# A six-layer local-attention network on one core: tiles with whole weights without token halves, weight loads one per pair, and the last layer norm moved under the last pair

## The chip, the cores and the metric

The kernel runs on one core of a Trainium2 chip. Its engines run side by side, each with a queue of its own that it works through in order, and they wait for each other through semaphores: PE (TensorE, matrix products; PEld is its weight load), DVE (VectorE), ACT (ScalarE), POOL (GpSimd) and SP (SyncE, which here only issues DMAs). The metric is the device time in microseconds (us), median of the runs.

## The reference

Two blocks, each between layer norms and each added to its input. The first, a gated linear attention, is not touched but for what runs beside it. The second is six layers (DEPTH) of attention and feed-forward over x of 2 sequences x 1024 tokens x 128 channels, in float32:

```
def attn_layer(x, Wqkv, qs, ksc, Wo):          # 16 heads of 64, window 32
    q, k, v = split(x @ Wqkv)
    q, k = l2norm(q) * qs, l2norm(k) * ksc     # per head
    q, k = rotary(q) * scale, rotary(k) / scale
    out = local_attention(q, k, v)             # each window of 32 sees itself and the one before
    return out @ Wo
def ffn_layer(x, g, bln, W1, b1, W2, b2):      # hidden 341
    a, gate = split(layernorm(x) * g + bln @ W1 + b1)
    return a * gelu(gate) @ W2 + b2
for i in range(DEPTH):
    x = attn_layer(shift_tokens(x), ...) + x   # half of the channels shifted by one token
    x = ffn_layer(shift_tokens(x), ...) + x
return x_in + layernorm(x)
```

(In the second function the norm's scale and offset come before the product with W1.)

## The kernel before

**Three phases.** `phase_one` computes the first block, `phase_two` the six layers, `phase_three` the last norm and the output. Each is a block of its own with a barrier at its end: no engine enters the next before all have left the last.

**Tiles and pairs.** The work of phase two is cut into tiles of 128 tokens of one sequence. Two tiles at the same position (seq 0 and 1) are a pair; a layer has 8 pairs, and all layers have 48 pairs, 96 tiles. `run` calls `step(a)` once per tile on every engine. It is a software pipeline: step `a` works on keys and queries of tile `a`, on normalised keys of the tile two before (`m`), on scores, softmax and values of the tile three before (`t`), on the output of the tile four before (`o`), and at its second half on the attention sum of the pair two before (`w`) and on the feed-forward part of the pair three before (`f`, `g`). The last steps, after tile 95, only drain. The order on each engine is the order in which `step` is written.

**One tile's keys and queries.** PE projects x by the weights into banks 0 to 3 (`project`). DVE multiplies them by cosines and sines (`turn_keys`, `kq` and `kq_sin`, L1272) and ACT squares them (`sqr`, L1119). POOL adds the two turned parts (`add_turned`, L822 and L823, two instructions each for keys and for queries), adds the squares in halves (`halve_squares`, L828), and later multiplies by the inverse norm (`normalise`, L835, two instructions a call). DVE sums the halves (`ss`, L1446), and after the second tile of a pair runs a chain of 12 small instructions to `inv` (`inverse_norms`, L1280 to L1298). POOL also makes the table of cosines, `turn_tab`, once per pair (L902), from `rope_in`, which a DMA brings. The product of softmax numerators and reciprocals for half a tile, `pn` (L881), is POOL's too.

**Products in three parts.** Most projections split x and the weights into a rounded part and the rest: `x_hi`, `x_lo` (POOL, L874 and L887) and `w_hi` (ACT, L1172), `w_lo` (DVE, `rest_of_weights`, L1383; 6 instructions a layer, two in each of three steps). While a layer's parts are not ready, the layer's first two tiles (three for queries) use whole float32 weights (`whole_weights`, L915). PE nevertheless waits for `x_split`, the semaphore of `x_lo`, for every tile:

```
                    pe.wait_ge(x_split, a.index + 1)
                    weights_ready(a, 0)
```

**Loads.** SP issues all DMAs from one queue: the shift and the halo of the values (`vs<-vn`, L738 and L733) for each tile, `rope_in`, and the weights. `Wqkv` of the next layer goes out in three DMAs of 512 KB behind the layer's first pair.

**The end.** DVE writes the last pair's x into `XS` (L1370, channels 64 to 127 one column to the right, as the shift wants it). Then phase three copies XS to `XU` without the shift, transposes 16 blocks (L1499), takes statistics (L1521, L1525), inverse deviations on POOL (L1508, L1510), normalises (L1531), adds `X1` (L1536) and stores in four DMAs (L1544).

## Time and profile before

| | |
|---|---|
| median of 3 runs | 1771.65 us (1768.33 to 1775.95) |
| the profiled execution, its own time | 1771.65 us |
| its span in the trace | 1769.9 us |
| DVE busy in the span | 1601.3 us (90%) |
| PE busy | 1600.0 us (90%) |
| POOL busy | 1462.8 us (83%) |
| ACT busy | 1202.3 us (68%) |
| phase one, phase two, phase three in the span | 0 to 153.3, 153.3 to 1752.5, 1752.8 to 1769.9 us |

Times in the trace count from the start of the span. A row of the timeline gives the start, the duration, the engine, the line of the kernel, the operation, and the tiles written and read; in brackets stands the idle time just ahead of it and who ended it. A busy PE is not a PE at its peak, since matmuls overlap.

### The profile page before, as it was taken

Reading aid. Unit: us, or ns where it says so; the run is one execution under the profiler, and the core shown is the slowest. Engines: PE = TensorE matmul, PEld = TensorE weight load, DVE = VectorE, ACT = ScalarE, POOL = GpSimd, SP = SyncE. Lnnn points to the kernel's source line nnn. Section 1 sums busy time; section 2 is a strip of 40 time slices with the busy share of each in tenths; the row PEclk is TensorE's granted clock in tenths of the full one; section 3 lists DMA queues with packets and bytes.
Section 4 is the critical chain, followed back from the end, with each engine's and each line's share of the span. In section 5 each row is a group of like instructions: output and inputs, shape, how many; then the busy total and the mean of one; then the engine's idle time right before and its main releaser. Section 6 shows DMA issues by size and latency. Waiting matters only on the chain. (4 is left out here: it accounts for less than half of the span.)

```text
span 1769.9 us, 59538 instructions
## 1 busy us (share of the span) xinstructions
PE 1600.0 (90%) x24668; PEld 1245.8 (70%) x24668; DVE 1601.3 (90%) x2986; ACT 1202.3 (68%) x2198; POOL 1462.8 (83%) x1496
## 2 busy tenths in 40 slices
PE   6863589999999999999999999999999999999984
PEld 2331378887778777788876788877788877788863
DVE  5986799999999999999999999999999999999954
ACT  4012467787777877778787777787787877777761
POOL 2864899898888988899988899898899988989821
PEclk9986899999999999999999999999999999999996
DMA  5000021111131111211111311111311111211110
GB/s 145 0 1 9 13 79 41 29 48 37 46 97 30 44 41 40 80 53 44 41 40 33 100 44 41 29 44 40 89 44 41 44 41 29 67 41 41 38 35 24
DMA packets 48204, 80.73 MB, mean 46 GB/s; under 512 B 13428, under 2 KB 32258, under 8 KB 47810
## 3 DMA queue, kind: packets, MB, share of 16 engines
q1 hardware_dynamic: 47938, 76.94, 15.2%
q8 instruction: 197, 3.23, 0.8%
q14 instruction: 69, 0.57, 0.1%
HBM read 25.80 MB, written 1.05 MB: 15 GB/s over the span
## 5 line engine op out<-in xcount | busy, mean ns | idle before, releaser
L835 POOL TENSOR_TENSOR kq<-kq,inv 128x512 f32<-128x512 f32 x384 | 393.3, 1045 | 8.8 <-DVE inv L1298 8.2
L822 POOL TENSOR_TENSOR kq<-kq,kq_sin 128x512 f32<-128x512 f32 x192 | 245.0, 1276 | 66.9 <-DVE kq_sin L1272 66.9
L1119 ACT ACTIVATE sqr<-PS 128x512 f32<-128x512 f32 x384 | 209.1, 603 | 114.8 <-DVE kq_sin L1272 114.4
L1272 DVE TENSOR_TENSOR kq<-PS,turn_tab 128x1024 f32<-128x1024 f32 x192 | 234.4, 1221 | 35.3 <-PE PS L915 14.9
L823 POOL TENSOR_TENSOR kq<-kq,kq_sin 128x512 f32<-128x512 f32 x192 | 253.9, 1322 | 0.0
L918 PE MATMUL PS<-w_hi,x_hi 128*128 128x512 f32 x492 | 227.8, 463 | 25.4 <-POOL x_lo L887 15.4
L828 POOL TENSOR_TENSOR sqr<-sqr 128x512 f32<-128x512 f32 x192 | 242.1, 1279 | 7.7 <-ACT sqr L1119 7.6
L1161 ACT ACTIVATE pT<-PS 64x512 f32<-64x512 f32 x384 | 227.3, 592 | 10.8 <-PE PS L932 4.7
L1272 DVE TENSOR_TENSOR kq_sin<-PS,turn_tab 128x1024 f32<-128x1024 f32 x192 | 233.0, 1214 | 0.0
L932 PE MATMUL PS<-ident,kq 128*128 128x128 f32 x1536 | 209.3, 274 | 16.2 <-ACT pT L1161 15.2
L1130 ACT ACTIVATE kT<-PS 128x512 f32<-128x512 f32 x192 | 115.2, 600 | 148.9 <-PE PS L932 147.9
L932 PEld LDWEIGHTS PS<-ident,kq 128*128 128x128 f32 x1536 | 177.7, 141 | 52.5 <-issue 35.5
L920 PE MATMUL PS<-w_hi,x_lo 128*128 128x512 f32 x492 | 195.1, 397 | 0.0
L919 PE MATMUL PS<-w_lo,x_hi 128*128 128x512 f32 x492 | 194.4, 395 | 0.0
L990 PE MATMUL PS<-pT,vs 128*64 128x64 f32 x3072 | 189.7, 225 | 0.5 <-issue 0.4
L990 PE MATMUL PS<-pT,vn 128*64 128x64 f32 x3072 | 185.0, 222 | 0.1
L881 POOL TENSOR_TENSOR pn<-ex,er 128x512 f32<-128x512 f32 x96 | 100.1, 1043 | 100.0 <-POOL x_hi L874 48.0
L1087 PE MATMUL PS<-o_T,w_o 128*128 128x256 f32 x768 | 174.0, 380 | 1.5 <-ACT o_T L1124 1.5
L990 PEld LDWEIGHTS PS<-pT,vs 128*64 128x64 f32 x3072 | 156.3, 138 | 25.5 <-issue 25.5
L990 PEld LDWEIGHTS PS<-pT,vn 128*64 128x64 f32 x3072 | 156.8, 138 | 0.3 <-issue 0.3
L1087 PEld LDWEIGHTS PS<-o_T,w_o 128*128 128x128 f32 x768 | 142.0, 190 | 19.4 <-issue 2.0
L963 PEld LDWEIGHTS PS<-kT,q_T 64*32 64x32 f32 x12288 | 128.0, 105 | 38.0 <-issue 37.7
(144 smaller groups left out, 3610.8 us busy)
## 6 DMA issues: line engine op xcount, KB each, us to landing
vs<-vn SPq DMA_DIRECT2D x96, 384.0 KB, 3.8
vs<-vn SPq DMA_DIRECT2D x94, 128.0 KB, 3.5
wkq<-in_Wqkv SPq DMA_DIRECT2D x12, 512.0 KB, 4.7
rope_in<-in_rope SPq DMA_DIRECT2D x48, 128.0 KB, 3.9
w_v<-in_Wqkv SPq DMA_DIRECT2D x6, 512.0 KB, 6.4
w_o<-in_Wo SPq DMA_DIRECT2D x6, 512.0 KB, 5.6
w<-in_W SPq DMA_DIRECT2D x6, 341.0 KB, 4.9
X<-in_x SPq DMA_DIRECT2D x2, 512.0 KB, 4.8
```

The lines of the kernel that those rows point to most:

```text
L822: nc.gpsimd.tensor_tensor(whole[:, :, 0:HALF], whole[:, :, 0:HALF], sines[:, :, HALF:DH], ALU.add)
L823: nc.gpsimd.tensor_tensor(whole[:, :, HALF:DH], whole[:, :, HALF:DH], sines[:, :, 0:HALF], ALU.add).then_inc(done, 1)
L828: nc.gpsimd.tensor_tensor(part[:, :, 0:HALF], part[:, :, 0:HALF], part[:, :, HALF:DH], ALU.add).then_inc(done, 1)
L835: nc.gpsimd.tensor_tensor(part, part, by.unsqueeze(2).to_broadcast([P, 8, DH]), ALU.mult).then_inc(hat, 1)
L918: nc.tensor.matmul(bank(b), hi, w_hi[:, columns], start=True, stop=False)
L920: return nc.tensor.matmul(bank(b), lo, w_hi[:, columns], start=False, stop=True)
L932: return nc.tensor.transpose(dst, src, ident[:, :])
L990: last = nc.tensor.matmul(out[:, :, parity, :], val[:, h * DH:(h + 1) * DH], pT[:, odd, i, h2 % 4, :, :], start=True, stop=True, skip_grou ...
L1087: last = nc.tensor.matmul(bank(WO_BANK)[:, 0:TWO], wo[:, h2, :], oT[:, h2, :, :].rearrange("p b t -> p (b t)"), start=(h2 == 0), stop=(h2 ...
L1119: nc.scalar.activation(sqr[:, 8 * b:8 * b + 8, :].rearrange("p h e -> p (h e)"), bank(b), ACT.Square).then_inc(done, 1)
L1161: last = nc.scalar.activation(pT[rows, half, :, :, wi, :], bank(S_BANK + half)[rows, :].rearrange("p (i g q) -> p i g q", g=4, q=WIN), ACT ...
L1272: return nc.vector.tensor_tensor(dst, src, wide(turn_tab[a.par][:, n, c, :]), ALU.mult)
```

## The change

Five edits:

1. **Entry.** The clearing of `kT`, `xm`, `warm` and `one` and the first `turn_tab` move into phase one's POOL program, ahead of its accumulation loop; the first two `rope_in` DMAs move to the end of phase one's first loads. PE, ACT and DVE no longer wait for `init` on entering; PE does before each mask.
2. **No token halves for whole weights.** For the first two tiles of each layer `x_hi` and `x_lo` are not made, and PE waits for x itself (`x_ready`). In the first steps of the first layer the halves for the next tile are made at the head of POOL's step.
3. **DVE order.** `rest_of_weights` stands ahead of the sum of squares `ss`, not behind it.
4. **Loads.** The three `Wqkv` DMAs of the next layer go out one each behind the third, fourth and fifth pair.
5. **The last norm.** Phase three is gone. In the last layer DVE writes x unshifted, so that `XS` can be transposed as it is. The first 7 of 8 positions are transposed, measured and normalised inside the last steps, with the additions of `X1` for sequence 0 on POOL and for sequence 1 on DVE; the last position follows alone.

```diff
@@ phase one, POOL
             nc.gpsimd.memset(XS[:, :, 0:1], 0.0).then_inc(const_ready, 1)
+            resident["clear"](nc.gpsimd)
+            pool.wait_ge(resident["rope_loaded"][0], 16)
+            resident["turn_table"](nc.gpsimd, 0, 0)
@@ SP
-            def rest_of_layer(base, last):
-                for pair in range(base + 2, base + 2 * last):
+            def rest_of_layer(l):
+                for n in range(2, POS):
+                    pair = l * POS + n
                     pair_of_tiles(pair, pair % 2, pair + 4 < TILES // 2)
+                    if n == 2:
+                        sp.wait_ge(w_split, (l + 1) * W_CHUNKS)
+                        sp.wait_ge(v_done, (l * 2 * POS + 2) * 2)
+                        load_wk(l + 1)
+                    if n == 3:
+                        load_wq(l + 1)
+                    if n == 4:
+                        load_wv(l + 1)
...
+            dst = env["out"].rearrange("b (n t) d -> t b n d", t=P)
+            for part, (n0, n1) in enumerate(PARTS):
+                for b in range(BATCH):
+                    sp.wait_ge(end_summed[b], part + 1)
+                    sp.dma_start(dst[:, b, n0:n1, :], end_z[:, b, n0:n1, :]).then_inc(stored, 16)
@@ POOL, step
+                split = nxt.live and not whole_weights(nxt, 0)
+                if split and not t.live:
+                    round_tokens(nxt)
+                    rest_of_tokens(nxt)
...
-                if a.seq == 1 and ahead.live:
+                if a.seq == 1 and ahead.live and ahead.pair > 0:
...
             run(step)
+            for b in range(BATCH):
+                end_deviations(0, b)
+            end_sum(0)
+            for b in range(BATCH):
+                end_deviations(1, b)
@@ PE
+            def end_turn(part, b):
+                pe.wait_ge(x_ready, POS + LAST_PAIR + part)
+                pe.wait_ge(v_out, 2 * TILES)
+                pe.wait_ge(pt_out, 2 * TILES)
+                for n in range(*PARTS[part]):
+                    last = turn(end_x(b, n), XS[:, b, n * P:(n + 1) * P])
+                last.then_inc(end_turned, 1)
@@ PE, step
-                    pe.wait_ge(x_split, a.index + 1)
+                    if whole_weights(a, 0):
+                        pe.wait_ge(x_ready, x_parts(a))
+                    else:
+                        pe.wait_ge(x_split, splits(a))
...
                     last.then_inc(ln_in, 1)
+                    if f.pair == LAST_PAIR:
+                        end_turn(0, 0)
...
+                    pe.wait_ge(init, INIT)
                     put_mask(t, 0)
...
                     last.then_inc(up_done, 1)
+                    if f.pair == LAST_PAIR:
+                        end_turn(0, 1)
@@ ACT, step
                 if a.seq == 1 and g.live:
+                    if g.pair == LAST_PAIR:
+                        end_normalise(0)
                     act.wait_ge(last_done, g.pair + 1)
@@ DVE, step
+                    if g.pair == LAST_PAIR:
+                        end_offsets(1)
...
                     nc.vector.tensor_reduce(ss[:, a.seq, :], sqr[:, :, 0:HALF], AX_X, ALU.add).then_inc(ss_done, 1)
-                for n, done in enumerate((k_done, q_done, v_done)):
-                    if new_weights(a.index, 2 * n) is not None:
-                        rest_of_weights(new_weights(a.index, 2 * n), range(2 * n, 2 * n + 2), done)
```

In these pieces `PARTS` is positions 0 to 6 and position 7; `end_statistics` (DVE) takes `bn_stats` and `bn_aggr` of a part, `end_deviations` (POOL) the power of minus a half, `end_offsets` (DVE) minus mean times deviation, `end_normalise` (ACT) scale and offset of the 7 blocks of a sequence, `end_sum` the addition of `X1` to 7 blocks, and `end_last` (DVE) normalisation and addition of the last block.

POOL at the entry of phase two, before (L822 and L823 are `add_turned`, L828 `halve_squares`; each row says what it waits for):

```order
L874 TENSOR_TENSOR x_hi<-XS,one 128x128 [waits x_ready,init,small_loaded]
L887 TENSOR_TENSOR x_lo<-XS,x_hi 128x128 [waits x_rounded]
L902 TENSOR_TENSOR turn_tab<-rope_in,scales 128x256 [waits rope_loaded0]
L822 TENSOR_TENSOR kq<-kq,kq_sin 128x16x32 [waits k_turned]
L823 TENSOR_TENSOR kq<-kq,kq_sin 128x16x32
L828 TENSOR_TENSOR sqr<-sqr 128x16x32 [waits k_squared]
L828 TENSOR_TENSOR sqr<-sqr 128x16x32 [waits q_squared]
L874 TENSOR_TENSOR x_hi<-XS,one 128x128 [waits x_ready]
L887 TENSOR_TENSOR x_lo<-XS,x_hi 128x128 [waits x_rounded]
L822 TENSOR_TENSOR kq<-kq,kq_sin 128x16x32 [waits q_turned]
```

And now:

```order
L855 MEMSET vs 32x1024 x2
L868 TENSOR_TENSOR kq<-kq,kq_sin 128x16x32 [waits k_turned,small_loaded]
L869 TENSOR_TENSOR kq<-kq,kq_sin 128x16x32
L874 TENSOR_TENSOR sqr<-sqr 128x16x32 [waits k_squared]
L874 TENSOR_TENSOR sqr<-sqr 128x16x32 [waits q_squared]
L868 TENSOR_TENSOR kq<-kq,kq_sin 128x16x32 [waits q_turned]
L869 TENSOR_TENSOR kq<-kq,kq_sin 128x16x32
L881 TENSOR_TENSOR x_hi<-XS,one 128x128 [waits x_ready]
L886 TENSOR_TENSOR x_lo<-XS,x_hi 128x128 [waits x_rounded]
```

Ahead of the first addition only the clearing of `vs` is left; `x_hi` and `x_lo` of tiles 0 and 1 are gone, and those of tile 2 stand right behind the queries of tile 0.

DVE in the first step of the second layer, before:

```order
L1330 COPY o_T<-PS 128x4x128 [waits pv_done]
L1446 TENSOR_REDUCE ss<-sqr 128x32 [waits norm_chain,q_halved,k_halved]
L1383 TENSOR_TENSOR w_lo<-wkq,w_hi 128x512 [waits w_rounded,k_done]
L1383 TENSOR_TENSOR w_lo<-wkq,w_hi 128x512 [waits w_rounded]
L1272 TENSOR_TENSOR kq<-PS,turn_tab 128x1024 [waits tk_done,k_sum,k_done,tab_ready]
```

And now:

```order
L1423 COPY o_T<-PS 128x4x128 [waits pv_done]
L1508 TENSOR_TENSOR w_lo<-wkq,w_hi 128x512 [waits w_rounded,k_done]
L1508 TENSOR_TENSOR w_lo<-wkq,w_hi 128x512 [waits w_rounded]
L1582 TENSOR_REDUCE ss<-sqr 128x32 [waits norm_chain,q_halved,k_halved]
L1365 TENSOR_TENSOR kq<-PS,turn_tab 128x1024 [waits tk_done,k_sum,k_done,tab_ready]
```

The two subtractions start where the reduction did. The same swap is made in 18 steps in all.

DVE at the end of the program, now (before, the first and the fourth of these rows were followed by phase three):

```order
L1396 SCALAR_TENSOR_TENSOR u<-PS,b_all,ge 85x256 [waits gelu_last_done]
L1440 SCALAR_TENSOR_TENSOR end_shift<-end_mv,end_rstd 128x7 [waits end_moments,end_rstd_ready]
L1495 SCALAR_TENSOR_TENSOR XS<-PS,b_all,xm 64x2x128 [waits v_done,y2_done]
L1495 SCALAR_TENSOR_TENSOR XS<-PS,b_all,xm 64x2x128
L1429 BN_STATS end_stats<-PS 128x6 [waits end_turned]
L1433 BN_AGGR end_mv<-end_stats 128x2 [waits end_chain]
L1429 BN_STATS end_stats<-PS 128x6 [waits end_turned]
L1433 BN_AGGR end_mv<-end_stats 128x2 [waits end_chain]
L1455 TENSOR_TENSOR kq_sin<-kq_sin,X 128x896 [waits end_normed]
L1446 TENSOR_SCALAR kq_sin<-PS,end_mv,end_rstd 128x128 [waits end_rstd_ready]
L1449 TENSOR_TENSOR kq_sin<-kq_sin,X 128x128 [waits last_normed]
```

(`end_z`, the output tile, lies in the memory of `kq_sin` and is named so.) Behind the last write of XS there are now two statistics, one long addition and two short pairs; the second of these pairs is not shown.

## Rows read from the trace of the kernel before

**Rows 1.** Windows: length, busy PE, PEld, DVE, ACT, POOL, PEclk, DMA share, GB/s.
```profile
371.43:402.46 31.03, 30.37 (x509) 24.71 (x508) 29.50 (x56) 25.33 (x47) 28.24 (x30) 1.00 0.14 40
402.46:436.25 33.79, 31.96 (x505) 23.90 (x504) 32.38 (x58) 24.73 (x46) 29.25 (x30) 1.00 0.13 38
469.69:502.96 33.27, 31.28 (x510) 24.82 (x509) 32.40 (x58) 24.06 (x44) 29.23 (x31) 1.00 0.39 116
```

**Rows 2.** Timeline of the entry into phase two, POOL, PE and DVE.
```profile
153.31 0.56 POOL L802 MEMSET kT<- 128x256 f32 x2 [5.04 <-POOLq L202]
156.83 0.45 POOL L887 TENSOR_TENSOR x_lo<-XS,x_hi 128x128 fp32r<-128x128 f32 x1
...
157.54 5.63 PE L915 MATMUL PS<-wkq,XS 128*128 128x512 f32 x8 [6.57 <-POOL x_lo L887]
161.43 1.23 DVE L1272 TENSOR_TENSOR kq<-PS,turn_tab 128x1024 f32<-128x1024 f32 x1 [10.99 <-PE PS L915]
...
163.87 1.27 POOL L822 TENSOR_TENSOR kq<-kq,kq_sin 128x512 f32<-128x512 f32 x1 [5.89 <-DVE kq_sin L1272]
...
166.29 2.48 POOL L828 TENSOR_TENSOR sqr<-sqr 128x512 f32<-128x512 f32 x2
...
169.71 6.39 PE L915 MATMUL PS<-wkq,XS 128*128 128x512 f32 x8 [6.53 <-POOL x_lo L887]
170.01 3.08 DVE L1383 TENSOR_TENSOR w_lo<-wkq,w_hi 128x512 fp32r<-128x512 f32 x2
```

**Rows 3.** Timeline of the next pairs, DVE and POOL.
```profile
182.29 0.23 DVE L1280 TENSOR_SCALAR PS<-ss 128x64 f32<-128x64 f32 x1
...
185.34 1.21 DVE L1272 TENSOR_TENSOR kq<-PS,turn_tab 128x1024 f32<-128x1024 f32 x1
...
184.24 0.73 POOL L902 TENSOR_TENSOR turn_tab<-rope_in,scales 128x256 f32<-128x256 f32 x1
185.50 2.04 POOL L835 TENSOR_TENSOR kq<-kq,inv 128x512 f32<-128x512 f32 x2 [0.52 <-DVE inv L1298]
...
216.72 1.22 DVE L1272 TENSOR_TENSOR kq<-PS,turn_tab 128x1024 f32<-128x1024 f32 x1 [0.97 <-POOL turn_tab L902]
```

**Rows 4.** Timeline of DVE and POOL in the second layer's first step.
```profile
415.92 1.21 DVE L1446 TENSOR_REDUCE ss<-sqr 128x32 f32<-128x1024 f32 x1
417.05 3.28 DVE L1383 TENSOR_TENSOR w_lo<-wkq,w_hi 128x512 fp32r<-128x512 f32 x2
...
414.83 2.04 POOL L835 TENSOR_TENSOR kq<-kq,inv 128x512 f32<-128x512 f32 x2
...
418.06 1.72 POOL L823 TENSOR_TENSOR kq<-kq,kq_sin 128x512 f32<-128x512 f32 x1
```

**Rows 5.** Timeline of the end, all engines.
```profile
1740.34 0.70 POOL L817 TENSOR_TENSOR rstd<-vareps,minus_half 128x2 f32<-128x2 f32 x1
...
1743.29 5.46 PE L946 MATMUL PS<-xnT,w 128*128 128x256 f32 x12 [0.75 <-ACT xnT L1227]
1745.38 0.84 ACT L1168 ACTIVATE ge<-PS,b_all 128x256 f32<-128x256 f32 x2 [2.14 <-PE PS L946]
...
1751.49 0.98 DVE L1370 SCALAR_TENSOR_TENSOR XS<-PS,b_all,xm 64x256 f32<-64x256 f32 x2 [1.72 <-PE PS L1075]
...
1753.55 3.65 PE L1499 MATMUL PS<-ident,XU 128*128 128x128 f32 x16 [2.10 <-DVE XU L1517]
...
1757.01 1.65 DVE L1521 BATCH_NORM_STATS2 stats<-PS 128x6 f32<-128x128 f32 x8
...
1757.46 1.64 POOL L1510 TENSOR_TENSOR rstd<-rstd,minus_half 128x8 f32<-128x8 f32 x1
...
1765.54 1.28 DVE L1536 TENSOR_TENSOR z<-z,X 128x512 f32<-128x512 f32 x2
```

**Rows 6.** A window of the last feed-forward part, columns as in group 1.
```profile
1743.30:1747.00 3.70, 3.70 (x9) 2.91 (x10) 0.00 (x0) 0.84 (x2) 0.00 (x0) 0.50 0.00 0
```

**Rows 7.** POOL's 1024-element additions in phase one: count, min/median/max ns.
```profile
L255 POOL TENSOR_TENSOR oT<-oT,sqg x14: 2336/4267/4273, 51.9 to 109.5; 128x1024 f32<-128x1024 f32 x14
```

More of the change, by code:

```diff
@@ L561, in load_first @@
         small_load(b2_all[:, :], env["b2"].rearrange("l d -> d l"))
+        for pair in range(2):
+            load_rope(sp, pair, pair)
         assert 16 * len(small) == SMALL_LOADED
@@ L677, in whole_weights, with splits, x_parts @@
         return a.index % (2 * POS) < (2, 3, 2)[n]
+    def splits(a):
+        whole = 2
+        return a.index // (2 * POS) * (2 * POS - whole) + max(a.index % (2 * POS) + 1 - whole, 0)
+    def x_parts(a):
+        return 2 + 2 * a.seq if a.pair < POS // 2 else a.pair + 1
     def new_weights(s, at):
@@ L864, in step @@
                     halve_squares(1, q_halved)
-                if nxt.live:
-                    if isinstance(nxt.pair, int) and nxt.pair < POS // 2:
-                        pool.wait_ge(x_ready, 2 + 2 * nxt.seq)
-                    else:
-                        pool.wait_ge(x_ready, nxt.pair + 1)
-                    wait(pool, v_done, (nxt.index - 3) * 2)
-                    whole = tokens((0, P), nxt.seq, nxt.pos)
-                    hi, lo = x_hi[nxt.par][nxt.seq], x_lo[nxt.par][nxt.seq]
-                    nc.gpsimd.tensor_tensor(hi[:, :], whole, one[:, :].to_broadcast([P, P]),
-                                            ALU.mult).then_inc(x_rounded, 1)
-                    pool.wait_ge(x_rounded, nxt.index + 1)
+                if split and t.live:
+                    round_tokens(nxt)
                 if t.live:
@@ L1188, in round_values, with end_normalise @@
                     round_chunk(l, chunk)
+            def end_normalise(b):
+                act.wait_ge(end_shift_ready, b + 1)
+                for n in range(*PARTS[0]):
+                    last = nc.scalar.activation(end_z[:, b, n, :], end_x(b, n), ACT.Identity,
+                                                scale=end_rstd[:, b, n:n + 1], bias=end_shift[:, b, n:n + 1])
+                last.then_inc(end_normed, 1)
             def step(a):
@@ L1369, in add_hidden @@
                     rows = (r, r + 64)
-                    last = nc.vector.scalar_tensor_tensor(tokens(rows, slice(0, 2), g.pos, shift),
+                    place = 0 if g.layer == DEPTH - 1 else shift
+                    last = nc.vector.scalar_tensor_tensor(tokens(rows, slice(0, 2), g.pos, place),
                                                           pair_of(bank(Y2_BANK)[r:r + 64, 0:TWO]),
@@ L1440, in step @@
                     outputs(o, 1)
+                for n, done in enumerate((k_done, q_done, v_done)):
+                    if new_weights(a.index, 2 * n) is not None:
+                        rest_of_weights(new_weights(a.index, 2 * n), range(2 * n, 2 * n + 2), done)
                 if a.live:
```

255 lines of the change are left out of this document (121 added, 134 removed).

## The prediction

> **What bounds the kernel now.** I read the windows by pair first. In the steady part a pair takes 31.03 us, of which DVE is busy 29.50 at full clock; POOL has 28.24 and PE 30.37 (a busy PE includes overlap) [rows 1]. So DVE sets the pace and POOL is close behind. In the first pair of the second layer the same pair takes 33.79, in its third pair 33.27, and DVE has 32.38 and 32.40: the excess of 2.8 and 2.2 is the `w_lo` subtraction, which stands there on DVE (3.28 for two instructions [rows 4]). That comes back three times a layer. The weight loads raise the DMA share to 0.39 in one such pair (0.13 in the other), and the pair is no longer for it [rows 1]. Then the two ends, where no engine is full. At the entry PE does nothing until 157.54, 4.2 us after the first instruction behind the barrier (153.31), and DVE nothing until 161.43 [rows 2]. At the end, from the last write of XS (1751.49 + 0.98 = 1752.47 [rows 5]) to the end of the span at 1769.9, 17.4 us are phase three, one engine at a time.
>
> **The entry.** Before, PE's first product waits for `x_lo`, which stands behind the clearing [rows 2]. After, it needs only x: start at about 153.35, so everything of tile 0 comes 4.2 earlier: DVE's first turn at 157.25, all four by 161.85 (four instructions from 161.43 to 166.05 before), POOL's first addition at 159.7. The moved work (four memsets, a table of 0.73 [rows 3]) falls in phase one behind the small loads, where POOL has nothing to do until DVE brings the first product of the linear attention; that idle time hides it. If that cover were gone it would cost about 2 us.
>
> Then I follow POOL and DVE by their queues. One `add_turned` takes 2.42 (163.87 to 166.29), one call of halving 1.2 each, two 2.48 [rows 2]; `normalise` 2.04, the norm chain 3.05 (182.29 to 185.34), the table 0.73 [rows 3], the sum of squares 1.13 to its follower (415.92 to 417.05 [rows 4]). The pair `x_hi`, `x_lo` takes 0.9.
>
> - `w_lo` now starts at 161.8, beside POOL. Each of its two instructions waits for the POOL instruction that runs and then holds up the next by 0.45 (1.72 for 1.27 [rows 2, 4]). So POOL's additions end at 162.1, its halves at 165.4; sum of squares to 166.6; keys of tile 1 turned from 166.65 (PE's keys of tile 1 no longer wait for `x_lo`, which released them at 169.71 [rows 2]; they wait for the turn and ACT's squares of tile 0's keys, which are not late).
> - POOL: additions 169.0 to 171.45, halves to 173.95. DVE: sum and chain to 178.3. Tile 2 turned from 178.35; before 185.34 [rows 3], so 7.0 earlier.
> - POOL: `normalise` to 180.55, additions of tile 2 to 183.15, halves with two waits for `w_lo` to 186.5, `normalise` to 188.55, additions to 191.0, `normalise` to 193.0, additions of tile 3 to 195.45, halves to 197.95, `x_hi` 0.4, `pn` 1.0, `x_lo` 0.4, `normalise` 2.0, additions 2.4, table 0.7: 204.9. From tile 2 on POOL has no gap.
> - Tile 4 waits for that table, as before at 216.72 (0.97 idle, released by `turn_tab` [rows 3]). It starts at 205.0: **11.7 us earlier**. From here the order of waits is the old one, and the shift stays.
>
> Bounds: only 4.2 if nothing behind tile 0 were released; 12.7 if the POOL chain met no `w_lo`. I take 11.7, since each of its links is a row.
>
> **The starts of layers 2 to 6.** Removing `x_hi` and `x_lo` for two tiles frees 1.7 us of POOL a layer, but DVE is the bound: nothing by itself. What counts is where `w_lo` meets POOL. Before, it is issued at 417.05, waits for the end of an instruction that started at 416.83, runs some 0.55 (half of what the two waits leave of 3.28), and the second waits for L823 (1.72) [rows 4]. After, it is issued where the sum stood, 415.92. In the layer's first step POOL is 0.4 earlier (no `x_lo`): its second `normalise` instruction ends at 416.4, `w_lo` one runs to 417.0, L822 ends at 418.1, `w_lo` two at 418.65. That is 2.75 instead of 3.28: 0.5 saved. In the other two steps `x_lo` stays, the second `normalise` instruction (one every 1.0, so at 415.85 in terms of [rows 4]) starts 0.07 ahead of `w_lo`, which waits all of it: 3.1, some 0.1 saved. Five layers: 5 x 0.5 + 10 x 0.1 = 3.5; before, one of the fifteen was already short, so I take **3.0 us**. The other bound is on both sides: if `w_lo` meets the start of a longer instruction, 0.3 more each (-4.5 in all); if it comes first, see the rivals.
>
> The Trainium skill (SBUF — State Buffer, Who interferes with whom) says that a VectorE instruction with two SBUF inputs and a GpSimd one that reads SBUF exclude each other, and that the one issued first keeps the pair to its end. By that rule `w_lo` costs what is left of POOL's instruction and then its own time; the trace agrees (3.28 us for two, L823 stretched to 1.72 [rows 4]).
>
> The spread of the loads I cost at nothing: DVE has no more idle time where they stand together than elsewhere [rows 1]. In their new place each 512 KB goes ahead of a halo that ACT needs some 12 us later. If that cover failed, a wait of 4 us on ACT would follow in 15 pairs; nothing in the profile is that tight.
>
> **The end.** The transposes of sequence 0 (seven) stand where PE waits for POOL's deviation and DVE's norm: hidden. Those of sequence 1 stand between the `up` products and the last hidden chunk, which is on the path. 16 transposes took 3.65 at half clock [rows 5], so seven take 1.6; that delays gelu, gate and XS by **+1.65**, XS done at 1754.1. DVE's seven statistics (0.21 each [rows 5]) and seven aggregates (no more than as much again) take between 1.5 and 3.0, I take 2.1, nearer the lower end as they read 6 numbers, not 128; they run meanwhile. POOL's power of 7 columns takes 1.5 (0.70 for 2, 1.64 for 8 [rows 5]) and is done at 1753.0, so `end_offsets(1)`, which DVE must pass ahead of the XS write, does not hold it. If it were later, XS would wait for it one for one. ACT's seven normalisations (0.3 each between 0.2 and the 0.42 of 256 columns [rows 5]) are 2.1 from 1746.2, done before the last gelu at 1750.4.
>
> Behind XS: transpose, statistics and aggregates of two blocks, 1.4, to 1755.5; the addition of 896 columns on DVE, 1.12 (512 take 0.64 [rows 5]) and 0.6 for POOL's power in its way, to 1757.2; two last blocks, 0.6 each, the second after a POOL power that the addition has held up, to 1758.65. POOL's own addition of 896 columns takes 2.05 (1024 take 2.34 undisturbed, 4.27 beside DVE [rows 7]) and is done at 1755.1. From the last addition to the end of the span were 3.1 us (1765.54 + 1.28 to 1769.9 [rows 5]); I keep that. End at 1761.7 on the old scale: **8.2 us earlier**. Bounds: with POOL's addition at the disturbed 3.7, its powers wait 1.7 more: 6.5. With PE back at full clock: 11, below.
>
> **Sum.** 11.7 + 3.0 + 8.2 = 22.9 us. The profiled execution took 1771.65, which is also the median: 1771.65 - 22.9 = **1748.8**.
>
> **The rivals.**
> - *`w_lo` comes first.* In ten of fifteen steps it misses the start of a `normalise` instruction by 0.07 us. Does it win, the first subtraction takes 0.55 at once and the second waits for the held-up instruction: about 2.0 instead of 3.1, 1.1 saved each. All ten: 11 more, 1738. Against it: instruction spacing on both engines repeats to 0.02. Chance 0.13. By the skill's rule on the shared pair, named above, it is the issue order alone that decides this.
> - *The clock stays up at the end.* PE falls to half clock in the last feed-forward part (0.50 [rows 6]), after waiting; the twelve products there take 5.46 [rows 5], 2.6 less at full clock. The added transposes shorten the wait. Then the end is 11 earlier: 1746. Chance 0.12.
> - *The entry gives only its head.* DVE or POOL may find another wait behind tile 0 (PE is at half clock there). Then 4.2 to 8 instead of 11.7: 1752 to 1756. For it: PE's queries of tile 3 end only 0.2 before DVE wants them. Against: POOL has no gap in my chain. Chance 0.12.
> - *The moved norm gives nothing and the entry gives half*: same within 0.5%, 1763 to 1771. Chance 0.06.
> - *Slower.* Every mask on PE has one more semaphore to look at, in 96 tiles, ahead of the scores. PE is busy 30.37 of 31.03 [rows 1]. To cancel 22.9 us it would have to cost 0.24 per tile on the path, to be slower by 0.5% 0.33. Instructions with three or five waits follow each other in the rows without such a gap. 0.35 each would give 1782. Chance 0.03.
>
> **How the numbers follow.** The likeliest, 0.54, is the sum with each term within its bounds: 1744 to 1754. The first two rivals reach to 1738, but as a rule partly, so 1741 is low enough; the third reaches 1756, with 1 us for the measurement 1757. That leaves out no more than 0.2. About 0.5% (9 us) is what this measurement tells from no change: faster 0.91, same 0.06, slower 0.03.
>
> **What would show it.** PE's first product of phase two near 153.4; DVE's turns of tiles 1, 2 and 4 near 166.6, 178.4 and 205.0, the last ended by `turn_tab`; steady pairs at 31.03 as before, else the pace of DVE is not what I think; `w_lo` pairs at 2.75 and 3.1; the last write of XS done at 1752.47 - 14.7 + 1.65 = 1739.4, and 7.6 us from it to the end. Wrong would make it: a PE that cannot start at the barrier, a `turn_tab` that is late for another reason than POOL's queue, or an end held by `end_offsets(1)`.

## The result and the profile after

| | before | after |
|---|---|---|
| median, executions beside each other | 1773.16 us (1768.33 to 1775.95, 4) | 1750.84 us (1750.03 to 1754.31, 4) |
| the profiled execution, its own time and span | 1771.65, 1769.9 | 1754.31, 1752.4 |

The ratio is 0.9881, 95% interval 0.9854 to 0.9908: 1.2% faster. Forecast were 1748.8 (1741 to 1757). The profiled execution is the slowest of its four; its span is 17.5 us shorter than that of before. Medians, here and below, leave out three executions in a slow state (2609.39 us of before, 2192.72 of e4, 8405.5 of e7).

The entry, timeline of after; it answers to [rows 2, 3]:

```profile
153.40 6.19 PE L982 MATMUL PS<-wkq,XS 128*128 128x512 f32 x8 [2.15 <-PEq L200]
...
157.28 1.23 DVE L1365 TENSOR_TENSOR kq<-PS,turn_tab 128x1024 f32<-128x1024 f32 x1 [6.58 <-PE PS L982]
...
161.90 2.60 DVE L1508 TENSOR_TENSOR w_lo<-wkq,w_hi 128x512 fp32r<-128x512 f32 x2
166.85 1.22 DVE L1365 TENSOR_TENSOR kq<-PS,turn_tab 128x1024 f32<-128x1024 f32 x1
178.63 1.21 DVE L1365 TENSOR_TENSOR kq<-PS,turn_tab 128x1024 f32<-128x1024 f32 x1
205.25 1.23 DVE L1365 TENSOR_TENSOR kq<-PS,turn_tab 128x1024 f32<-128x1024 f32 x1 [2.11 <-POOL turn_tab L539]
```

The four turns shown are those of tiles 0, 1, 2 and 4. The last starts 11.47 us before that of [rows 3] (216.72), and `turn_tab` still ends its wait.

Windows by pair, after; columns as in [rows 1]: a steady pair, the first of the second layer, and one in the first layer:

```profile
363.10:394.12 31.02, 30.37 (x510) 24.78 (x509) 29.50 (x55) 25.19 (x47) 27.56 (x29) 1.00 0.14 41
394.12:427.35 33.23, 32.01 (x506) 23.89 (x505) 31.81 (x57) 24.88 (x46) 28.40 (x28) 1.00 0.14 38
266.97:299.33 32.36, 30.79 (x512) 25.21 (x511) 29.54 (x55) 23.93 (x44) 28.28 (x31) 1.00 0.19 55
```

The steady pair has kept its length (31.02) and the layer's first pair has come down from 33.79 to 33.23. The third row is new: DVE is busy as in the first row (29.54), yet the pair is 1.34 longer. The timeline of PE and DVE in it says where:

```profile
286.30 1.33 PE L1030 MATMUL PS<-kT,q_T 64*32 64x64 f32 x110
288.72 0.38 PE L1030 MATMUL PS<-kT,q_T 64*32 64x64 f32 x18 [1.09 <-issue]
...
289.16 0.69 DVE L1403 TENSOR_REDUCE mx<-PS 128x8 f32<-128x512 f32 x1 [1.31 <-PE PS L1030]
```

The 128 score products of a tile have no wait among them, and PE stops after 110 for 1.09 us; DVE's maxima wait 1.31 for them. "Issue" means that nothing the profile shows was waited for. I call this a pause. The waits of PE list 19 in the whole span of after, and 6 in that of before (us in total, times, longest). First before, then after:

```profile
PE PS L963 <- issue: 2.8, 6, 0.9
```

```profile
PE PS L1030 <- issue: 9.6, 19, 1.3
```

The end, timeline of after; it answers to [rows 5]:

```profile
1733.56 3.75 PE L1013 MATMUL PS<-xnT,w 128*128 128x256 f32 x8 [0.75 <-ACT xnT L1320]
1737.11 1.70 PE L999 MATMUL PS<-ident,XS 128*128 128x128 f32 x7
1738.60 1.16 PE L1013 MATMUL PS<-xnT,w 128*85 128x256 f32 x4
1741.31 1.48 POOL L902 TENSOR_TENSOR end_rstd<-end_rstd,minus_half 128x7 f32<-128x7 f32 x1
1741.45 1.53 PE L1156 MATMUL PS<-u,w 128*128 128x256 f32 x6 [1.70 <-DVE u L1396]
1742.76 2.07 POOL L908 TENSOR_TENSOR kq_sin<-kq_sin,X 128x896 f32<-128x896 f32 x1
1742.82 2.03 DVE L1440 SCALAR_TENSOR_TENSOR end_shift<-end_mv,end_rstd 128x7 f32<-128x7 f32 x1 [1.51 <-POOL end_rstd L902]
1744.77 0.98 DVE L1495 SCALAR_TENSOR_TENSOR XS<-PS,b_all,xm 64x256 f32<-64x256 f32 x2
```

The write of XS stands behind `end_offsets(1)` (`end_shift`, 7 columns), which waits for POOL's power and then lasts 2.03 us. Its twin for sequence 0 took 0.17. XS is done at 1745.75, and the span ends 6.65 us later (17.4 before).

**The balance of the two profiled spans.** Pairs are measured from the start of one last instruction of the inverse norms (L1298, now L1391) to the next; that of the last pair stands at 1680.90 before and 1672.54 after.

| stretch | before | after | change |
|---|---|---|---|
| to the turn of tile 4 | 216.72 | 205.25 | -11.5 |
| 15 pairs at the starts of layers 2 to 6 | 501.7 | 498.4 | -3.3 |
| the rest up to the last inverse norm | 962.5 | 968.9 | +6.4 |
| from there to the end of the span | 89.0 | 79.9 | -9.1 |

The sum is -17.5. The third row is what the forecast did not have. The last write of XS is done at 1745.75 where the forecast has 1739.4, most of it by this row.

### The profile page after: what moved, and what is told of

The parts are those of the page before. It is cut to its first block, busy times and chain, and to the rows that moved or that the text cites. A ratio compares the mean times of both kernels' runs of the same rounds, so it can differ in the third digit from the quotient of the medians.

```text
span 1752.4 us, 59584 instructions
## 1 busy us (share of the span) xinstructions
PE 1597.5 (91%) x24668; PEld 1244.2 (71%) x24668; DVE 1593.1 (91%) x2969; ACT 1205.6 (69%) x2208; POOL 1458.2 (83%) x1477
## 3 DMA queue, kind: packets, MB, share of 16 engines
q8 instruction: 198, 3.24, 0.8%
## 4 chain that ended last, share of the span: by engine, by line
PE 42%; DVE 19%; POOL 11%; issue 9%; ACT 9%; DVEq 0%; POOLq 0%; ACTq 0%
PE PS L1168 9%; PE PS L999 8%; PE PS L1065 5%; ACT pT L1245 4%; DVE kq_sin L1365 4%; DVE kq L1365 4%; PE PS L1013 3%; POOL kq L868 3%; PE PS L1030 3%; PE PS L985 3%; POOL kq L869 3%; PE PS L987 3%; PE PS L986 3%; PE PS L1156 2%; ACT L1326 2%
## 5 line engine op out<-in xcount | busy, mean ns | idle before, releaser
L868 POOL TENSOR_TENSOR kq<-kq,kq_sin 128x512 f32<-128x512 f32 x192 | 251.8, 1312 | 59.2 <-DVE kq_sin L1365 59.2
L869 POOL TENSOR_TENSOR kq<-kq,kq_sin 128x512 f32<-128x512 f32 x192 | 253.2, 1319 | 0.0
L999 PE MATMUL PS<-ident,kq 128*128 128x128 f32 x1536 | 208.8, 274 | 16.4 <-ACT pT L1245 14.7
L1030 PE MATMUL PS<-kT,q_T 64*32 64x64 f32 x12288 | 147.5, 225 | 9.7 <-issue 9.6
```

Of the source, the lines that this page charges most:

```text
L868: nc.gpsimd.tensor_tensor(whole[:, :, 0:HALF], whole[:, :, 0:HALF], sines[:, :, HALF:DH], ALU.add)
L869: nc.gpsimd.tensor_tensor(whole[:, :, HALF:DH], whole[:, :, HALF:DH], sines[:, :, 0:HALF], ALU.add).then_inc(done, 1)
L999: return nc.tensor.transpose(dst, src, ident[:, :])
L1030: last = nc.tensor.matmul(bank(S_BANK + odd)[WIN * g:WIN * g + WIN, block_at * KEYS:(block_at + 1) * KEYS], qT[rows, h2, WIN * win:WIN * w ...
```

## The experiments

On the pauses there were three theories. A: the spread loads cause them. B: they depend on where an instruction lies in PE's stream, which the added wait changes. C: the added wait itself does it, by standing right ahead of the masks and scores. What decides between them stands below, at the end of e2, e6 and e10 and in e3, e5 and e11. The other question was what each part of the entry and of the end is worth.

"Excess" in the table is the sum over 29 pairs inside the layers (the fourth to the eighth of each, in the first layer from the one at 266.97 on) less 29 times 31.02; "pauses" is the row of waits shown above (the expectations count them in another way and name higher numbers). All medians are of executions beside others of the kernel before.

| kernel | median | span | pauses: us, times | excess |
|---|---|---|---|---|
| before | 1772.4 to 1774.6 | 1769.9 | 2.8, 6 | 1.4 |
| e5, before with the extra wait | 1777.92 | 1773.2 | 6.3, 15 | 5.7 |
| after | 1750.84 | 1752.4 | 9.6, 19 | 7.6 |
| e1, loads together | 1751.77 | 1751.3 | 6.9, 11 | 5.1 |
| e2, 64 products in phase one | 1751.18 | 1745.5 | 5.3, 10 | 3.7 |
| e4, end in another order | 1748.55 | 1745.7 | 5.5, 13 | 4.8 |
| e6, 64 products in phase two | 1751.17 | 1747.7 | 4.0, 10 | 3.0 |
| e10, 40 products in phase two | 1750.54 | 1748.2 | 4.6, 9 | 4.0 |
| e3, extra wait for two tiles only | 1747.45 | 1745.6 | 2.8, 8 | 0.9 |
| e8, as e3, reduction first | 1756.90 | 1755.6 | 4.3, 7 | 1.7 |
| e9, as e3, clearing in phase two | 1748.99 | 1747.7 | 4.7, 12 | 3.8 |
| e11, as e3, the wait behind the scores | 1748.06 | 1745.8 | 4.3, 9 | 3.2 |
| e12 (and e7), as e3 and e4 together | 1746.72 (1747.82) | 1747.5 | 5.1, 8 | 3.1 |

**e1: the loads together again.** The three calls go out behind the first pair, as before the change.

```diff
             def start_of_layer(l):
                 pair_of_tiles(l * POS, 0)
+                if l < DEPTH - 1:
+                    next_weights(l)
...
+            def next_weights(l):
+                sp.wait_ge(w_split, (l + 1) * W_CHUNKS)
+                sp.wait_ge(v_done, (l * 2 * POS + 2) * 2)
+                load_wk(l + 1)
+                load_wq(l + 1)
+                load_wv(l + 1)
```

> The changed kernel with edit 4 undone: the three 512 KB loads of Wqkv go out together again behind the first pair of each layer. In the changed kernel nine pairs hold a pause of PE in the middle of the score products, in which it waits for nothing the profile shows, and each lengthens its pair by 0.5 to 1.5 us, some 7 us together (31.03 is the steady pair). Theory A, the spread loads cause it (they were in flight or just landed when PE paused at 287.6 and 351): the pauses in the third, fifth and later pairs of the first layer go, at least 3 us of the 7, and the span is near 1749. Rival B, the loads have no part in it and only the place of the instruction stream counts: the pauses stay where they are, within 1 us in total, and the span stays near 1752.

Ratio to before 0.9872 (0.9853 to 0.9890), the same as after. The pair at 330.53, 32.57 long in after, is 31.02, but it is short in e2, e4 and e6 too, with the loads spread; of after's other seven long pairs, six stay long (31.28 to 31.93). So theory A falls as the main cause. But the longest pause of all kernels is in this one. Timeline of e1, its weight loads and PE's products, and the window of the pause (columns as in [rows 1]):

```profile
730.19 0.33 SPq L549 DMA_DIRECT2D wkq<-in_Wqkv  x1
730.57 0.43 SPq L552 DMA_DIRECT2D wkq<-in_Wqkv  x1
731.04 0.43 SPq L555 DMA_DIRECT2D w_v<-in_Wqkv  x1
731.52 0.43 SPq L558 DMA_DIRECT2D w_o<-in_Wo  x1
...
733.45 1.19 PE L1032 MATMUL PS<-kT,q_T 64*32 64x64 f32 x98
738.36 0.68 PE L1032 MATMUL PS<-kT,q_T 64*32 64x64 f32 x30 [3.72 <-issue]
```

```profile
734.50:738.30 3.80, 0.14 (x14) 0.00 (x0) 2.49 (x3) 3.16 (x6) 3.34 (x4) 0.77 0.95 299
```

PE stands still while the DMA engines are 0.95 busy with the four loads. They were so before that too, with PE at work. The window 2 us ahead of the pause, then queue q8, which brings PE's instructions (see below), in the window 728.4:736.8; in 728.4:735.7 the list has q1 alone:

```profile
732.00:733.00 1.00, 1.00 (x6) 0.63 (x5) 1.00 (x2) 0.32 (x1) 1.00 (x2) 1.00 0.97 365
```

```profile
q1 hardware_dynamic: 1235, 2.23, 79.7%
q8 instruction: 1, 0.02, 0.7%
```

No packet of instructions began from 728.4 to 735.7; one began at 735.79 and PE went on at 738.36. This pair and the next took 35.26 and 32.93 (33.10 and 31.01 in after), 4.1 us.

**e2, e6 and e10: the same work at another place of PE's instruction stream.** Tiny products of ident by one of its columns are added where PE waits anyway: 64 in phase one, 64 ahead of the keys of tile 1, and 40 there.

```diff
@@ e6 (e10 has 40 for 64; e2 has 64 at PE's start in phase one, in bank(7))
+                    if a.index == 1:
+                        for _ in range(64):
+                            nc.tensor.matmul(bank(4)[0:1, 0:1], ident[:, 0:1], ident[:, 0:1], start=True, stop=True)
                     for j in range(2):
                         project(a, j, j).then_inc(k_done, 1)
```

> The changed kernel with 64 products of one row by one column put ahead of PE's first transposes in phase one, where PE waits for data; nothing later is changed, but each later PE instruction stands 64 products later in its stream. Theory B, the pauses come from where the refills of PE's instruction stream fall: other pairs show the pauses, and their sum changes by more than 2 us either way. Theory A, only the loads matter: the same pairs pause by the same amounts, within 0.2 us each, and the span is 1752 plus at most 1 for the head.

> The changed kernel with 64 tiny products put into phase two, ahead of the keys of tile 1, where PE waits for x anyway. The same 64 in phase one moved nothing: pauses stayed behind product 97 to 99 of 128. Theory B2 (what counts is where an instruction lies in the stream of phase two): each later product stands 128 instructions later, so the pauses leave products 97 to 99 and their places change in nearly every pair; their sum may go either way by some 3 us. Rival (the place in the pair decides, for instance the 97th product itself, or what else runs then): pauses stay behind products 97 to 99 in the same pairs.

> The changed kernel with 40 instead of 64 tiny products ahead of the keys of tile 1. With 64 (128 instructions with their weight loads) the pauses stayed behind product 97 to 99 of the scores, whether the 64 stood in phase one or in phase two. Theory B3 (the stream is refilled in pieces of which 128 instructions are a multiple, so 64 products could not show a shift): with 40 products the pauses leave products 97 to 99 and come 40 products earlier, behind 57 to 59. Rival (the place in the pair decides, not the place in the stream): they stay behind 97 to 99.

Ratios 0.9867 (0.9849 to 0.9885), 0.9874 (0.9858 to 0.9889) and 0.9882 (0.9867 to 0.9896). With 64 products in either phase the long pairs are the same ones as in after (but for the pair at 330.53), and where a pause stays it keeps its place; the lengths differ, and there are 10 pauses in each for 19. One place, weight loads of the scores, first in after, then in e6:

```profile
1520.58 1.01 PEld L1030 LDWEIGHTS PS<-kT,q_T 64*32 64x32 f32 x97 [0.24 <-issue]
1522.29 0.29 PEld L1030 LDWEIGHTS PS<-kT,q_T 64*32 64x32 f32 x31 [0.70 <-issue]
```

```profile
1516.38 1.01 PEld L1030 LDWEIGHTS PS<-kT,q_T 64*32 64x32 f32 x97 [0.24 <-issue]
1517.83 0.29 PEld L1030 LDWEIGHTS PS<-kT,q_T 64*32 64x32 f32 x31 [0.44 <-issue]
```

With 40 the long pairs are others: in after those at 618, 1035 to 1099 and 1516, in e10 those at 775 to 839, 1256 and 1573 to 1605, about five pairs later in the first two groups and two in the last, and pauses still come behind the 97th product or later as a rule, not behind the 57th. So theory B3 was right that the place in the stream counts and wrong in where in the pair it shows. Its arithmetic was mine and off by two; the pages of after, e6 and e10 give it (instructions in all, then the queue that brings them):

```profile
span 1752.4 us, 59584 instructions
...
q8 instruction: 198, 3.24, 0.8%
q14 instruction: 69, 0.57, 0.1%
```

```profile
span 1747.7 us, 59840 instructions
```

```profile
span 1748.2 us, 59744 instructions
```

The columns of a queue are packets, MB and share. 3.81 MB for 59584 instructions are 64 bytes each, and a packet of the first queue holds 3.24 MB / 198 = 16.4 KB, 256 instructions. The 64 products are 256 instructions, exactly one packet, and so can move nothing against the packets; the 40 are 160.

**The pauses and PE's packets of instructions.** The trace ties the two together. PE's products, weight loads and waits are 50684 of the rows of after, at 64 bytes 3.24 MB, just what q8 brings; q14 has the other engines' 8900. Number PE's rows in order of time: all 137 pauses of the 13 profiles (the counts of the table) end at a row whose number is 193 or 194 more than a multiple of 256. So each stands at a boundary of packets. The one at row 256k + 193 ends 2.2 to 3.0 us after the start of the k-th q8 packet, and at none of the 2558 such boundaries of these profiles did PE go on sooner than 2.16 us after that start. A pause is PE waiting for its next 256 instructions.

In the scores a boundary costs most where PE has just run through most of a packet quickly. The 128 products of a tile's scores, 256 instructions, take 1.27 us when nothing holds them. In 67 to 71 of a kernel's 96 tiles no boundary stands behind product 96, and they take 1.27 to 1.32 on average; in the other 25 to 29 tiles 1.47 to 1.73.

**e3, e5 and e11: the extra wait.** e3 takes it away but for tiles 0 and 1; e5 puts it into the kernel before; e11 is e3 with the wait in every tile behind the scores.

```diff
@@ e3, on after
-                    pe.wait_ge(init, INIT)
+                    if t.index < 2:
+                        pe.wait_ge(init, INIT)
                     put_mask(t, 0)
@@ e5, on before
+                    pe.wait_ge(init, INIT)
                     put_mask(t, 0)
@@ e11, on e3
                 if t.live:
+                    pe.wait_ge(init, INIT)
                     probabilities(t, 0)
```

> The changed kernel, but PE looks at the semaphore of the clearing ahead of the masks of tiles 0 and 1 only, not in all 96 tiles. If the extra wait costs time in each step (rival 'slower' of the prediction), up to 0.02 us a tile or 2 us in all is won in steady pairs (31.03 becomes shorter). If it is hidden, steady pairs stay at 31.03. If waits stand as entries of PE's instruction stream, the pauses also move to other pairs (theory B); if not, every pair repeats within 0.1 us (theory A or no entry of its own).

> The kernel before, with one line added: PE looks at the semaphore of the clearing ahead of the masks of every tile, as the changed kernel does. It has long been reached. Theory B (each such wait is one more entry in PE's instruction stream and moves where the stream is refilled): pauses inside the score products go from 15 with 6.2 us to 25 or more with over 11 us, and the span grows by 2 to 7 us from 1769.9, with the longer pairs after products 97 to 99 of 128. Rival (the pauses in the changed kernel come from its other edits): within 1 us of 1769.9, and the pauses stay at the 15 places where the kernel before has them.

> The changed kernel with the clearing looked at ahead of the masks for tiles 0 and 1 only (12 pauses inside the scores, span 1745.6), and the same satisfied wait put back in every tile, but behind the scores, ahead of the transposes of the softmax numerators. Theory B (an entry more per tile in PE's stream, wherever it stands): pauses come back, 25 or more with over 10 us, steady pairs of the first, fourth and sixth layers are longer by 3 us or more in all. Theory C (a wait right ahead of the masks and scores stops PE from running ahead): no more than 15 pauses, span within 1 us of 1745.6.

Ratios to before: e3 0.9853 (0.9837 to 0.9868), e5 1.0027 (1.0017 to 1.0037), e11 0.9865 (0.9850 to 0.9879). The wait alone makes the kernel before 4.0 us slower by the medians (1777.92 to 1773.88), with pauses of 6.3 for 2.8 us. Of the changed kernel and its variants, the six with it ahead of the masks have medians from 1748.55 to 1751.77, the four without (e3, e7, e9, e12) from 1746.72 to 1748.99: 1750.7 and 1747.7 on average, 3 us apart. By the ratios to before, 0.9865 to 0.9882 and 0.9851 to 0.9868, it is 3 us too, and the two groups just touch. The steady pair is 31.02 in both: the wait costs nothing by itself, only through pauses. e11, with as many waits at another place, is at 1748.06 (0.9865) with 9 pauses. The ratio falls where the two groups touch, and 9 pauses are no fewer than in e2, e6 and e10 (10, 10 and 9), which have the wait ahead of the masks: e11 does not speak for theory C. Nor would one profile settle it: e12 has e3's order on PE, and its excess is 3.1 where e3's is 0.9, so one profile's excess tells by 2 us at best.

The places of the boundaries speak for theory B. The wait is a row of its own in PE's stream: a steady pair has 1048 rows of PE with it and 1046 without, so the boundaries fall elsewhere in the scores, though not late in more tiles (27 to 29 with it, 27 or 28 without). In the seven kernels with it ahead of the masks 7 tiles each have the boundary behind products 96 to 100, and their products take 1.8 us on average; in the five without it (before among them) fewer than one tile each has it there, and 9 have it behind 101 to 106, at 1.37. In e11 it is 4 tiles at 1.76 and 4 at 1.41. Seven tiles at half a microsecond each are the size of the 3 to 4 us. Why a boundary behind product 96 costs more than one behind 101 stays open.

**e8 and e9: the parts of the entry.** e8 is e3 with the sum of squares ahead of `w_lo` (edit 3 undone), e9 is e3 with the clearing and the first table at POOL's head in phase two and waits of ACT and DVE for them (edit 1 undone but for the early `rope_in` loads and for PE, which still does not wait on entering).

```diff
@@ e8
-                for n, done in enumerate((k_done, q_done, v_done)):
-                    if new_weights(a.index, 2 * n) is not None:
-                        rest_of_weights(new_weights(a.index, 2 * n), range(2 * n, 2 * n + 2), done)
                 if a.live:
...
                     nc.vector.tensor_reduce(ss[:, a.seq, :], sqr[:, :, 0:HALF], AX_X, ALU.add).then_inc(ss_done, 1)
+                for n, done in enumerate((k_done, q_done, v_done)):
+                    if new_weights(a.index, 2 * n) is not None:
+                        rest_of_weights(new_weights(a.index, 2 * n), range(2 * n, 2 * n + 2), done)
@@ e9, POOL, phase two
+            env["resident"]["clear"](nc.gpsimd)
             for buf in vs:
                 nc.gpsimd.memset(buf[0:WIN, :], 0.0).then_inc(init, 1)
...
+            turn_table(nc.gpsimd, 0, 0)
```

> The changed kernel with the clearing looked at for tiles 0 and 1 only (span 1745.6), and edit 3 undone: the sum of squares stands ahead of w_lo again. Theory: w_lo then meets POOL's longer instruction again; a pair of them takes 3.28 instead of 2.75 in a layer's first step, the layer-start pairs become 33.79, 33.44 and 33.27 instead of 33.22, 33.25 and 33.08, about 0.9 a layer, and the span is 4 us longer (1749.6). Rival: the shorter layer starts come from the missing token halves (edit 2), not from the order; then w_lo stays at 2.75 and 3.1 and the span within 1 us of 1745.6.

> The changed kernel with the clearing looked at for tiles 0 and 1 only on PE (span 1745.6, tile 4's turn at 205.46), and edit 1 undone: the four memsets and the first table stand at the head of POOL's program of phase two again, and DVE and ACT wait for them. Theory (only the missing token halves matter, POOL's clearing lies in its idle time before the first addition): PE starts at 153.4 and tile 0 is turned at 157.3 or up to 0.5 later, the span is within 1 us of 1745.6. Rival (the moved clearing is what frees the entry): DVE's first turn comes 2 us later or more and the span is 1747.6 to 1749.8.

e8: ratio 0.9907 (0.9892 to 0.9921), 9.4 us slower than e3 by the medians (9.6 by the ratios) where 4 were expected. `w_lo` did not go back to 3.28: timeline of DVE in e8, at the place of [rows 4], the second layer's first step, and a pair later:

```profile
408.77 2.82 DVE L1509 TENSOR_TENSOR w_lo<-wkq,w_hi 128x512 fp32r<-128x512 f32 x2
441.70 3.22 DVE L1509 TENSOR_TENSOR w_lo<-wkq,w_hi 128x512 fp32r<-128x512 f32 x2
```

The same two in after:

```profile
407.73 2.72 DVE L1508 TENSOR_TENSOR w_lo<-wkq,w_hi 128x512 fp32r<-128x512 f32 x2
440.56 3.13 DVE L1508 TENSOR_TENSOR w_lo<-wkq,w_hi 128x512 fp32r<-128x512 f32 x2
```

So the missing `x_lo` (edit 2) gives the half microsecond of the first step and the order only 0.1 each. The rest of what the order is worth is on PE. Timeline of PE in e8, where the products of the second step wait for `w_lo`:

```profile
445.07 0.76 PE L985 MATMUL PS<-w_hi,x_hi 128*128 128x512 f32 x1 [1.70 <-DVE w_lo L1509]
445.63 0.63 PE L986 MATMUL PS<-w_lo,x_hi 128*128 128x512 f32 x1
446.06 0.63 PE L987 MATMUL PS<-w_hi,x_lo 128*128 128x512 f32 x1
```

and the window behind the wait, in this layer and in the next (columns as in [rows 1]):

```profile
445.07:450.20 5.13, 5.13 (x20) 3.99 (x20) 3.94 (x5) 2.35 (x5) 4.53 (x5) 0.68 0.00 0
701.90:707.00 5.10, 5.10 (x148) 3.98 (x148) 5.10 (x7) 3.68 (x6) 4.81 (x5) 1.00 0.02 3
```

PE waits 1.70 for it in each of five layers (the kernel before: 7.8 us, five times; after: 2.4 us, five times). In two of five the granted clock is down behind the wait (0.68 and 0.67), as in the first row, and the pair takes 34.65 and 34.72 instead of 33.3. In before it stayed at 1.00 behind all five of these waits, four of them 1.75 long; that the fallen clock makes the two pairs longer is read from these windows and not tested by itself. Those two make 2.7 us, the 0.1 to 0.3 of the other starts 2.3 (15 pairs: 502.9 for 497.9). The entry gives 3 to 4 us: tile 4's turn is at 208.49 in e8 and 205.46 in e3, the inverse norms next to it at 207.33 and 203.11. There too PE waits for `w_lo`, which it does not in e3:

```profile
191.77 0.47 PE L985 MATMUL PS<-w_hi,x_hi 128*128 128x512 f32 x1 [3.36 <-DVE w_lo L1509]
```

What is left is one pause (1.3 us) and the drain.

e9: ratio 0.9868 (0.9854 to 0.9883). From PE's first product to tile 4's turn are 51.78 us (152.10 to 203.88); in after 51.85 (153.40 to 205.25). With the token halves of the first tiles gone, moving the clearing gave nothing; with them in place it was not tried. e9's span of 1747.7 is what its rival forecast, but by pauses (excess 3.8 for 0.9), not by a later first turn. Phase one itself ends between 152.1 and 154.4 from one profile to the next.

**e4, e7 and e12: the end.** POOL's long addition also waits for DVE's offsets of sequence 1; e7 and e12 are one kernel, this and e3's edit; rows and span are those of e12.

```diff
                 pool.wait_ge(end_normed, 1)
+                pool.wait_ge(end_shift_ready, 2)
                 nc.gpsimd.tensor_tensor(end_z[:, b, n, :], end_z[:, b, n, :], X1[:, b, n, :],
```

> The changed kernel, but POOL's addition of X1 to 896 columns of sequence 0 also waits for DVE's offsets of sequence 1. In the changed kernel that offsets instruction took 2.03 us beside the addition where its twin took 0.17, and the last write of XS began at 1744.77, 1.8 after the last product. Theory: the addition held DVE by the shared access to SBUF; then the offsets take 0.17, the last write of XS starts at 1743.05 and the end is 1.8 us earlier (1750.6 in the span). Rival: the offsets instruction is long for another reason, or what follows waits for ACT's normalisation or the later stores of sequence 0 instead; then the end moves by less than 0.5.

> The changed kernel with both mends: the clearing is looked at for tiles 0 and 1 only, and POOL's long addition waits for DVE's offsets of sequence 1. If the two are independent: span 1745.6 less 1.7 = 1743.9, median near 1745.7, the fastest so far. Rival: the second mend alone moved the end by 1.7 already and the pauses come back because the code behind them is the same: then the span is between 1744 and 1746.5 and the median no better than 1747.4.

> The same kernel as e7, for a profile of an execution that nothing disturbed: both mends. From the last inverse norm to the last write of XS there were 73.2 us in the changed kernel and 73.4 before that write began with the first mend alone. Theory: DVE's offsets take 0.17 and the write follows at once, some 1.8 us less from the last inverse norm to the end than the 81.0 of the first mend alone, and the span is near 1744. Rival: the time comes back elsewhere in the drain, since e7's median was no lower than that of the first mend alone: the offsets take 0.17, but the span stays at 1745 to 1746.5.

Timeline of the end of e4:

```profile
1737.81 0.17 DVE L1441 SCALAR_TENSOR_TENSOR end_shift<-end_mv,end_rstd 128x7 f32<-128x7 f32 x1 [1.52 <-POOL end_rstd L902]
1738.02 0.98 DVE L1496 SCALAR_TENSOR_TENSOR XS<-PS,b_all,xm 64x256 f32<-64x256 f32 x2
1738.12 2.07 POOL L909 TENSOR_TENSOR kq_sin<-kq_sin,X 128x896 f32<-128x896 f32 x1 [0.34 <-DVE end_shift L1441]
```

The offsets take 0.17 again. From the last inverse norm (1667.42) to the write of XS are 70.60 us, 72.23 in after: 1.63 won. With e3's edit it is 73.37 (e3) and 71.73 (e12): 1.64. In the medians this is not seen: e4 0.9865 (0.9841 to 0.9888), e7 0.9851 (0.9836 to 0.9866), e12 0.9855 (0.9839 to 0.9871), e3 0.9853. The span of 1744 forecast for the two edits together was missed by 3.5 (1747.5). Of the kernels run, those without the wait (e3, e7, e12) are the fastest, some 3 us under after; that e12 is better than e3 is not shown.

## Why the prediction was right, and where it was not

- **Entry, -11.7.** Right: -11.5, with PE at 153.40, the turns of tiles 1, 2 and 4 at 166.85, 178.63 and 205.25 (166.65, 178.35 and 205.0 forecast), and `turn_tab` behind POOL's queue as the last releaser. The clearing was hidden (e9). That the missing token halves give the rest is told by the rows, PE no longer waiting for `x_lo`; no run undid edit 2. The order of `w_lo` was counted in this term but its share not named: 3 to 4 us (e8).
- **Starts of the layers, -3.0.** Measured -3.3, with `w_lo` at 2.72 and 3.13 in every layer (2.75 and 3.1 forecast). "`w_lo` comes first" did not happen once. The step overlooked that the order also shortens PE's wait for `w_lo` from 1.8 to 0.5 us. In before that wait lengthened no pair (33.4 in all but one); in e8 it cost 2.7 us in two layers.
- **"Steady pairs at 31.03 as before".** This step failed. The clean pairs have it, but the excess inside the layers rose from 1.4 to 7.6 in the profiled execution (3.0 to 7.6 over the kernels with the wait). The rival "slower" had named the place, the semaphore ahead of each mask, and asked whether the look at it takes time, which it doesn't; I had not asked what it does to PE's supply of instructions. As a size it is 3 to 4 us (e5, e3), 0.03 to 0.04 per tile where that rival needed 0.24.
- **Spread of the loads, nothing.** As a sum right (e1: same median). Not nothing in its parts: together, the loads held PE's instructions for 3.7 us once, in one profile.
- **End, -8.2.** Measured -9.1, by other parts. The sentence that `end_offsets(1)` "does not hold" the write of XS failed: POOL's power was done in time, 0.2 before PE's last product, but the addition behind it made the offsets 2.03 instead of 0.17 long. I had priced that collision for the later addition (0.6) and for the powers, not for this one. By the shared pair of the Trainium skill (SBUF — State Buffer, Who interferes with whom), the one issued first keeps it to its end; the trace agrees, 1742.76 before 1742.82, and the 2.03 end with POOL's 2.07. Against this 1.8 stand three gains: the last four `hidden` products ran at a granted clock of 0.89 (1.16 us, while the eight before them took 3.75 at 0.50), so that PE's part with the seven transposes went from 5.46 to 6.20 only; the drain up to those products was 1.4 shorter (before had two pauses there, 0.6 together, after none); and from XS to the end were 6.65 instead of 7.6. The shorter drain is luck and not edit 5: e5, which differs from before by the wait alone, is 2.25 shorter from the last inverse norm to its end (86.72 for 88.97), as its packets fall elsewhere.
- **The clock stays up at the end** came true in part: for the last four products only.

Summed: forecast -22.9, measured -17.5 between the two profiled executions, -20.8 from 1771.65 to the median and -22.3 between the medians. That the time came out within 2.0 us of 1748.8 is in part luck: the other three executions took 1750.03 to 1751.62 where the profiled one, with its 6.4 us that the forecast did not have, took 1754.31, and no row tells which part was shorter in them. In the profiled one the three terms that were forecast came out within 1 us, the end by parts that offset each other.

## What to carry to other kernels

Where an engine runs through hundreds of short instructions, count them: a pause without a releaser can stand where its next packet of 256 instructions comes late, and one more instruction per step, such as a wait that is always satisfied, moves these places. Put one-time waits into the steps that need them. Ask of every long two-input addition on POOL which short DVE instruction on the critical path could meet it, and order them by a semaphore if need be. When parts of an edit are priced in one term, undo them one at a time: here the order of `w_lo` gave 3 to 4 us of the entry, the moved clearing nothing once the halves were gone, and the halves, by the rows, the rest.

## What the runs showed of the hardware

- PE stops inside a run of 128 products without waits. These pauses last 0.2 to 1.3 us, and once 3.72 while the DMA engines were 0.95 busy. All 137 in 13 profiles stand at a multiple of 256 PE instructions plus 193 or 194 and end 2.2 to 3.0 us after the start of the packet (16.4 KB, 256 instructions) of that number. The long pairs stay the same when 256 instructions are put ahead and move by two to five pairs when 160 are.
- In e1, with four loads in flight, such a packet began 7.4 us after PE had passed the boundary before (728.43 to 735.79); the median over all boundaries is 0.9.
- They are not the same from one profile to the next with the same order on PE: one pair took 32.57 in after and 31.00 in e4.
- After a wait of 1.70 us in steady work the granted clock fell in two of five layers of e8 (0.68 and 0.67 over the next 5.1 us) and stayed at 1.00 in the other three; in before it stayed at 1.00 after four such waits of 1.75.
